# Odd expert tiles scattered into a second tensor, merged by one accumulating transfer

### Which function is being tuned?

```python
xn2 = _layernorm(x, norm2_w, norm2_b).reshape(-1, C)        # 1152 x 192
logits = xn2 @ w_gate
top_vals, top_idx = jax.lax.top_k(logits, TOPK)             # 2 of 8
gates = jax.nn.softmax(top_vals, axis=-1)
gates_full = jnp.zeros((T, E), xn2.dtype).at[jnp.arange(T)[:, None], top_idx].add(gates)
def body(acc, p):
    w1, bb1, w2, bb2, g = p
    h = jax.nn.gelu(xn2 @ w1 + bb1, approximate=False)
    return (acc + g[:, None] * (h @ w2 + bb2), None)
moe_out, _ = jax.lax.scan(body, jnp.zeros_like(xn2), (W1, b1, W2, b2, gates_full.T))
return x + moe_out.reshape(Bx, Nx, C)
```

### What was edited?

The scatters of tiles 1, 3, 5, 7, 9 and 11 go to a second tensor in DRAM, odd_scratch, in a chain with a semaphore of its own; those of tiles 0, 2, ... 10 stay in the first chain. Ahead of scatter 12 one transfer on GpSimd's queue adds odd_scratch to the output, once both chains have landed so far, and scatter 12 waits for that transfer. From tile 12 on there is one chain as before. odd_scratch is cleared, and the spare rows of the output stored, early in the kernel from a cleared tile in SBUF; the memset and the store that did this late for the spare rows fall away. VectorE's wait for a free YG goes to the chain that the tile belongs to.

```diff
--- before.py
+++ after.py
@@ -38,6 +38,7 @@
 MT = (2 * TOK + E * 127) // 128
 FULL = 2 * TOK // 128
 PAIRED = FULL - 2
+APART = 12
 XW = 256 + E
 EPS = 1e-5
 FAR = -1e38
@@ -380,6 +381,9 @@
         base_stored = sem("base_stored")
         gathered = [sem(f"gathered{i}") for i in range(3)]
         scattered = sem("scattered")
+        odd_scattered = sem("odd_scattered")
+        zeroed = sem("zeroed")
+        merged = sem("merged")
         we_ready = sem("we_ready")
 
 
@@ -522,6 +526,7 @@
         WE = [rvw[:, 0:HID + HID // 2], fcarve(HID + HID // 2)]
         BIAS = [fcarve(HB) for _ in range(4)]
 
+        odd_dram = nc.dram_tensor("odd_scratch", [TOK + 128, C], F32).ap()
         v_dram = nc.dram_tensor("v_scratch", [TOK, NH * HW], F32).ap()
         xh_dram = nc.dram_tensor("xh_scratch", [TOK, XW], F32).ap()
 
@@ -569,6 +574,10 @@
             load("projw", PROJW[C1 + 1:128, 1, :], projw[C1 + 1:128, 1, :])
             load("gatew", GATEW[:, 0, :], gatew[:, 0, :])
             load("gatew", GATEW[0:C1, 1, :], gatew[0:C1, 1, :])
+            sp.wait_ge(warm_ready, 1)
+            sp.dma_start(odd_dram[:, :].rearrange("(p t) c -> p t c", p=128),
+                         O[:, 0, :].unsqueeze(1).to_broadcast([128, TILES + 1, C])).then_inc(zeroed, 16)
+            sp.dma_start(out[TOK:TOK + 128, :], O[:, 0, :]).then_inc(zeroed, 16)
             wo_seen = n_experts = 0
 
             def experts(upto):
@@ -629,20 +638,19 @@
             sp.dma_start(xh_dram[:, 256:XW].rearrange("(t p) e -> p t e", p=T), GF).then_inc(gates_stored, 16)
             sp.wait_ge(h_done, TILES)
             sp.dma_start(out[0:TOK, :].rearrange("(t p) c -> p t c", p=T), H[:, :, :]).then_inc(base_stored, 16)
+            sp.wait_ge(base_stored, 16)
             sp.wait_ge(index_ready, 1)
-            sp.dma_start(out[TOK:TOK + 128, :], O[:, 0, :]).then_inc(base_stored, 16)
-            sp.wait_ge(base_stored, 32)
             n_used = used(sp)
 
             def landed(a):
 
                 if a >= MT:
-                    sp.wait_ge(scattered, 16 * MT)
+                    sp.wait_ge(scattered, 16 * (MT - APART // 2))
                     return
                 with sp.If(n_used > a):
                     landed(a + 2)
                 with sp.Else():
-                    sp.wait_ge(scattered, 16 * a)
+                    sp.wait_ge(scattered, 16 * (a - APART // 2))
 
             landed(FULL)
 
@@ -711,13 +719,29 @@
                 pool.indirect_dma_start(XG[j % 3], None, xh_dram[:, :],
                                         bass.IndirectOffsetOnAxis(ap=IG[:, j:j + 1], axis=0)).then_inc(gathered[j % 3], 16)
 
+            def merge():
+
+                pool.wait_ge(odd_scattered, 16 * (APART // 2))
+                pool.wait_ge(scattered, 16 * (APART // 2))
+                pool.dma_start(out[0:TOK, :].rearrange("(p t) c -> p (t c)", p=128),
+                               odd_dram[0:TOK, :].rearrange("(p t) c -> p (t c)", p=128), accum_op=ALU.add, max_dma_last_dim=8192).then_inc(merged, 16)
+
             def scatter(j):
                 taken(pool, ("y", j))
                 if j == 0:
                     pool.wait_ge(index_ready, 1)
-                    pool.wait_ge(base_stored, 32)
-                else:
-                    pool.wait_ge(scattered, 16 * j)
+                    pool.wait_ge(base_stored, 16)
+                    pool.wait_ge(zeroed, 32)
+                if j < APART and j % 2:
+                    if j > 1:
+                        pool.wait_ge(odd_scattered, 16 * (j // 2))
+                    pool.indirect_dma_start(odd_dram[:, :], bass.IndirectOffsetOnAxis(ap=IS[:, j:j + 1], axis=0),
+                                            YG[j % 2], None, compute_op=ALU.add).then_inc(odd_scattered, 16)
+                    return
+                if j == APART:
+                    pool.wait_ge(merged, 16)
+                elif j:
+                    pool.wait_ge(scattered, 16 * (j // 2 if j < APART else j - APART // 2))
                 pool.indirect_dma_start(out[:, :], bass.IndirectOffsetOnAxis(ap=IS[:, j:j + 1], axis=0),
                                         YG[j % 2], None, compute_op=ALU.add).then_inc(scattered, 16)
 
@@ -726,6 +750,8 @@
             for j in range(0, PAIRED - 2, 2):
                 for k in (j + 5, j + 6):
                     gather(k)
+                if j == APART:
+                    merge()
                 scatter(j)
                 scatter(j + 1)
             n_used = used(pool)
@@ -1176,6 +1202,8 @@
             def weighted(p):
                 ps = full(dve, ("pv", p))[:, 0:NS * SW].rearrange("p (h x) -> p h x", x=HW)
                 ch.step(dve.reciprocal(RI[:, p % 2, :], ps[:, :, HD]))
+                if p == 0:
+                    dve.wait_ge(zeroed, 32)
                 if p >= 2:
                     full(dve, ("ot", p - 2))
                 freed(TTR(O[:, p % 2, :].rearrange("p (h d) -> p h d", h=NH), ps[:, :, 0:HD],
@@ -1300,7 +1328,6 @@
             ch.step(RED(EJ[:, :], EJC[:, :, :], AX.X, ALU.add))
             ch.step(TS(EJI[0:T, :], EJ[:, :], float(E - 1), None, ALU.min))
             ch.then(TS(USED[0:T, :], END[:, E - 1:E], 1.0 / 128, None, ALU.mult))
-            ch.then(dve.memset(O[:, 0, :], 0.0))
 
             ps = full(dve, ("list",))
             TS(IG[:, :], ps[:, 0:MT], -1.0, 0.0, ALU.add, ALU.max).then_inc(list_ready, 1)
@@ -1331,7 +1358,11 @@
                     weights(j + 2)
                 dve.wait_ge(gate_taken, j + 1)
                 if j >= 2:
-                    dve.wait_ge(scattered, 16 * (j - 1))
+                    odd = min(j - 1, APART) // 2
+                    if (j - 2) % 2 and j - 2 < APART:
+                        dve.wait_ge(odd_scattered, 16 * odd)
+                    else:
+                        dve.wait_ge(scattered, 16 * (j - 1 - odd))
                 e = dve.value_load(EJI[0:1, j:j + 1], min_val=0, max_val=E - 1)
                 if j:
                     taken(dve, ("y", j - 1))
```

### What did one profiled run look like?

One profiled execution on the slowest core, in us unless ns is written; L12 is line 12 of the kernel. 1 busy time (PEld: TensorE's weight loads), 2 busy tenths in 40 slices (PEclk: granted clock), 3 DMA queues, 4 the chain that ended last, 5 costly groups with the idle time before them and its releaser, 6 DMA issues.

```text
span 338.8 us, 7332 instructions
## 1 busy us (share of the span) xinstructions
PE 304.0 (90%) x2495; PEld 257.4 (76%) x2495; DVE 198.4 (59%) x529; ACT 187.2 (55%) x491; POOL 82.6 (24%) x88
## 2 busy tenths in 40 slices
PE   8997996689698999999988999999999999999940
PEld 5985784467467696859766788798999999999930
DVE  0734998797997663145666888876244444444240
ACT  1044444924669647668778997224655555555420
POOL 9710002000000102010100001113345666666332
PEclk9999999959979999999999999999999999999995
DMA  7990000000000069169713343223123333333222
GB/s 218 359 319 10 0 3 0 1 0 2 0 0 0 0 216 333 38 175 291 231 45 82 86 116 126 80 61 103 46 41 56 57 56 57 51 53 52 28 28 23
DMA packets 24112, 29.18 MB, mean 86 GB/s; under 512 B 6138, under 2 KB 19818, under 8 KB 24074
## 3 DMA queue, kind: packets, MB, share of 16 engines
q1 hardware_dynamic: 20186, 23.87, 23.5%
q0 software_dynamic: 3888, 4.81, 9.1%
HBM read 23.56 MB, written 5.11 MB: 85 GB/s over the span
## 4 chain that ended last, share of the span: by engine, by line
PE 52%; DVE 14%; DMA 10%; ACT 9%; issue 7%; SPq 3%; POOL 2%; POOLq 1%; DVEq 0%; ACTq 0%
PE banks L1666 7%; DMA out<-ffn 6%; PE banks L1637 6%; PE banks L1505 5%; PE banks L1389 5%; PE banks L1395 4%; PE banks L1390 4%; PE banks L1646 3%; PE banks L1398 2%; ACT patch L901 2%; PE banks L1472 2%; DMA patch<-in_xp 2%; PE banks L1473 2%; PE banks L1549 1%; PE banks L1561 1%
## 5 line engine op out<-in xcount | busy, mean ns | idle before, releaser
L689 POOL TENSOR_TENSOR rs<-va,consts 128x4 f32<-128x4 f32 (+3 forms) x16 | 14.6, 914 | 187.3 <-DVE va L1040 99.3
L972 ACT ACTIVATE ffn<-banks,ffn 128x128 f32<-128x128 f32 x120 | 33.1, 376 | 29.8 <-PE banks L1646 24.4
L721 POOL DMA_INDIRECT out<-ffn x20 | 32.4, 1622 | 37.0 <-DMA out<-ffn 27.5
L1666 PE MATMUL banks<-arena,ffn 128*128 x240 | 41.1, 327 | 0.0
L1666 PEld LDWEIGHTS banks<-arena,ffn 128*128 128x128 f32 x240 | 38.7, 190 | 0.3 <-issue 0.2
L711 POOL DMA_INDIRECT vs<-xh_scratch,ffn x21 | 21.2, 1010 | 18.6 <-issue 8.2
L791 ACT ACTIVATE ht<-banks,chans 128x256 f32<-128x256 f32 (+3 forms) x32 | 16.9, 584 | 10.1 <-PE banks L1445 9.8
L1505 PE MATMUL banks<-rvw,ffn 128*128 128x192 f32 x108 | 19.2, 328 | 1.1 <-ACT ffn L872 1.1
L1338 DVE TENSOR_SCALAR kvrw<-patch,ffn 128x192 f32 x20 | 6.6, 329 | 22.8 <-issue 13.3
L1430 PEld LDWEIGHTS banks<-arena,patch 128*128 128x128 f32 x108 | 17.8, 190 | 1.9 <-issue 1.0
L1430 PE MATMUL banks<-arena,patch 128*128 128x192 f32 x108 | 19.0, 329 | 0.2
(11 more groups left out here) (233 smaller groups left out, 701.3 us busy)
## 6 DMA issues: line engine op xcount, KB each, us to landing
arena<-in_w SPq DMA_DIRECT2D x8, 576.0 KB, 7.6
patch<-in_xp SPq DMA_DIRECT2D x8, 384.0 KB, 6.2
arena<-in_w1a SPq DMA_DIRECT2D x8, 384.0 KB, 7.0
vs<-v_scratch SPq DMA_DIRECT2D x24, 114.8 KB
arena<-in_w1b SPq DMA_DIRECT2D x16, 96.0 KB, 5.8
out<-h SPq DMA_DIRECT2D x1, 864.0 KB
ffn<-in_kfw SPq DMA_DIRECT2D x1, 768.0 KB, 7.8
patch<-in_b SPq DMA_DIRECT2D x1, 768.0 KB, 4.5
```

The costliest lines, as they stand in the source:

```text
L721: pool.indirect_dma_start(out[:, :], bass.IndirectOffsetOnAxis(ap=IS[:, j:j + 1], axis=0), YG[j % 2], None, compute_op=ALU.add).then_inc(s ...
L972: ins = A(HST[j % 2][:, 128 * m:128 * (m + 1)], ps[:, 128 * (m % 3):128 * (m % 3 + 1)], ACT.Gelu, bias=BIAS[j % 4][:, m:m + 1])
L1666: ins = mm(ps[:, 0:C], HST[j % 2][:, 128 * k:128 * (k + 1)], W2[:, bass.ds(e, 1), C * k:C * (k + 1)], start=(k == 0), stop=(k == HB - 1))
```

### What were the times without the change?

| what | value |
|---|---|
| time, median of 3 runs (lowest to highest) | 339.16 us (338.88 to 339.6) |
| span of the profiled execution | 338.8 us |
| PE (TensorE) busy | 304.0 us, 90% |
| DVE (VectorE) busy | 198.4 us, 59% |
| ACT (ScalarE) busy | 187.2 us, 55% |
| POOL (GpSimd) busy | 82.6 us, 24% |
| scatters (line 721) | 20, 32.4 us on GpSimd, 1,622 ns each |
| idle time of GpSimd ahead of scatters that a landing scatter ended | 27.5 us, 10 times |
| TensorE busy from 320 to 330 us, and from 330 us on | 5.75 us, 0 us |

### What happened to the run time?

Slower: a run takes 2.4% more time than it did.

The changed kernel takes 348.0 us (median of 4; 347.24 to 348.28) against 339.04 us (median of 4 runs of the kernel before): 1.0239 times as long, with a 95% interval of 1.0202 to 1.0276.

A forecast was written before the change was run, and what follows sets the result against it. The scatter chain from tile 12 on was taken to set the end; merge issue near 299.4 plus 6.5 to 7 us starts scatter 12 about 3.9 us late, spacing unchanged, giving 343.0 us, range 340.2 to 348.0.

The forecast's parts named there:

- the end is the start of scatter 12 plus a fixed chain: Expert stage, from tile 12 on: the scatter chain, not TensorE, sets the end; time moves as scatter 12's start moves.
- with the same spacing: Last chain: scatters 12 to 19 stay one chain spanning 30.78 us, as in the kernel before.
- two chains have little to win: Before scatter 12: the free run can't be used fully; 3.2 us is left for the merge to break even.
- TensorE paces gather 18: Ahead of the merge: gather 18 waits for VectorE to take gate 15, ending at 298.04 whatever the scatters do.
- When the merge is issued: GpSimd's order: behind gather 18, with 1 us for that gather and 0.3 between, issued near 299.4.
- scatter 11 was expected to be issued near 293.3: End of the two chains: scatter 11 issued near 293.3 instead of 298.11, landing near 297.
- What the merge costs: Between merge issue and scatter 12: moving 0.88 MB with accumulation, taken as 6.5 to 7 us.
- The prediction's own two parts: Merge transfer: 5.7 us for 55 KB per engine at 9.8 GB/s, plus about 2 us to land.
- clearing the second tensor is free: Early in the kernel: the clearing falls behind the loads and costs nothing.
- the later start of scatter 12: Start of the last chain: scatter 12 starts near 306.5 instead of 302.61, about 3.9 us late.
- the friendlier row: Merge price: the plain load of 768 KB that took 4.5 us to land.

### Why the direction was right and the size less than half

Here a scatter is the indirect transfer by which GpSimd adds one gated tile to the output, a gather the one that fetches the tokens of a tile, and the merge the transfer that adds the second tensor to the output ahead of scatter 12.

**The cause.** The kernel is 9.0 us slower (6.9 us in a single later execution) mainly because scatter 12 (the first to wait for the merge), and with it the last chain of eight scatters, has to wait for the merging transfer. With the merge left out and the two chains kept the kernel took 338.98 us, the time of before (ratio 1.0004, 0.9979 to 1.0028); with a single chain of scatters and the merge ahead of scatter 12 it took 347.25 us. Counted from the same work of TensorE, scatter 12 starts 6.7 us later than before, which is that wait, and the eight scatters from 12 to 19 span 32.73 us instead of 30.78, 2.0 us whose cause stays open.

**That the end is the start of scatter 12 plus a fixed chain** was the frame of the prediction. Its first half held: with the merge in a kernel of one chain, with the merge as a plain copy, and with the merge ahead of the two gathers that precede it, scatter 12 started 8.2, 3.3 and 4.2 us later than before, and the time was 8.2, 2.9 and 4.3 us longer. The second half, "with the same spacing", was a step that failed: it left out 2.0 us. In the changed kernel the landings of scatters 14 and 17 take 4.85 and 4.32 us, and 4.79 and 4.61 us in a second profile of it, while its others take 3.4 to 3.8 us. What made these four late is not settled; the last section has what the profiles show of it.

**That two chains have little to win** held. The prediction read that TensorE paces gather 18, the one ahead of the merge, whatever the scatters do. Before, the chain needed 4.46 us a tile ((293.67 - 249.05) / 10 between the starts of scatters 0 and 10) and TensorE delivers one each 4.375 us (8.75 a pair), so the chain had fallen back by little when scatter 12 came.

```profile
249.05 1.63 POOL L721 DMA_INDIRECT out<-ffn  x1 [1.82 <-DVE ffn L1340]
...
293.67 1.62 POOL L721 DMA_INDIRECT out<-ffn  x1 [0.30 <-issue]
```

Without the merge scatter 12 started only 1.2 us earlier than before, and the time didn't change.

**When the merge is issued** was read within half a microsecond: 299.4 us on the clock of the profile before, measured 298.69 us in an execution that ran 1.21 us ahead there, which is 299.90. VectorE takes the gate of tile 15, gather 18 follows, and the merge stands behind it:

```profile
296.51 0.15 DVE L1349 COPY ffn<-vs 128x1 f32 x1 [1.08 <-issue]
```

The gather begins at 297.46 and the merge where it ends, at 298.69. Its place in this order costs 1.05 us: with the merge ahead of the two gathers it was issued that much earlier, counted from the same work of TensorE. That kernel took 343.27 us, but the rest of its gain lies in a merge of 7.94 us and in a last chain that was not stretched. One reading was off and cost nothing: scatter 11 was expected to be issued near 293.3, and came at 293.36 in the execution that ran 1.21 us ahead, so 1.3 us later, but still landed ahead of the gather that held the merge.

**What the merge costs** is the term that was most mis-sized: 6.5 to 7 us from its issue to the start of scatter 12, measured 9.43 us, and 8.00 us in a second profile of the changed kernel. The prediction's own two parts, 5.7 us for moving and 2 us to land, add to 7.7 us; it then took less, beside a plain load of 768 KB that lands in 4.5 us. The same view of the kernel before lists another plain load of that size at 7.8 us:

```profile
ffn<-in_kfw SPq DMA_DIRECT2D x1, 768.0 KB, 7.8
```

A plain copy of the 864 KB in the place of the merge does land in 5.2 us, and that kernel is 2.9 us slower than the one before; accumulating makes it 7.1 to 8.6 us in four profiles. In the packet records the 128 packets of 6,912 bytes take 0.59 to 0.61 us each when they accumulate and 0.31 us when they copy, and the whole stream 5.0 to 5.6 against 3.5 us. The two parts were near: 5.7 us was estimated for that stream, and for the 2 us to land, for which the prediction had no row, the four profiles show 1.6 to 1.8 us from issue to the first packet, and three of them 0.3 to 0.4 us from the last packet to the landing. What its sum left out is the 0.8 us from the landing to the scatter, and one late completion: in the first profile of the changed kernel 15 of the 16 increments of the merge's semaphore are in 7.12 us after the issue and the last comes at 8.63, 1.9 us behind the last packet of data; in the second all are in by 7.20.

The Trainium skill, DMA: Bandwidth & Descriptors, section "Anatomy of one DMA — SWDGE (gpsimd) path", fits a transfer from this queue as 2.0 us plus the bytes at 436 GB/s. For 884,736 bytes that is an estimate of 4.0 us. No run here agrees: the copy from DRAM to DRAM landed after 5.2 us, the accumulating one after 7.1 to 8.6 us, and the measurement decides.

**That clearing the second tensor is free** held: the kernel without the merge still clears it (960 KB, landed in 4.9 us early on) and is no slower than before.

**The sum.** Predicted was 3.9 us for the later start of scatter 12. Measured is 6.7 us for that start (2.3 us from the longer merge, 9.43 against the 7.1 us between the forecast issue at 299.4 and scatter 12 at 306.5; 0.5 us from its later issue), 2.0 us for the stretched landings and 0.1 us at the end: 8.8 us on the profiles, 9.0 us on the times. So two steps failed, the price of the merge and the unchanged spacing behind it. In the second profile, with 8.00 us for the merge and the same stretch, the sum is 7.5 us.

### What carries over to other kernels?

Splitting a chain of dependent transfers pays about the gap between the chain's pace and that of what feeds it; read both periods first (4.46 against 4.375 us a tile here, 1.2 us won over twelve tiles) before paying for a step that joins the halves. A joining step that the next link waits for lies on the path with its whole length, from its place in the issuing engine's order to the restart of the chain, and an accumulating transfer is not priced by a copy of the same bytes. When a sum is made of rows, take the sum, and count the restart behind a landing: trimming it towards the friendlier row lost 0.6 us here and the restart 0.8 us, of 4.9 us that the profiles lie above the forecast. The 2.0 us of stretched landings stood in no row of the kernel before.

### What did the runs show of the hardware?

Instruction loads coincide with late landings on the chain that everything waits for. In the window of scatter 14 of the changed kernel, from its issue to its landing, one of 16 KB is recorded on queue 8, and the GB/s in 40 slices show a thin tail after the main stream:

```profile
GB/s 0 0 0 173 35 35 35 173 69 35 69 69 69 104 104 69 69 0 51 44 69 126 132 299 89 63 19 0 0 0 6 13 13 6 13 0 0 0 0 0
...
q8 instruction: 1, 0.02, 1.2%
```

The window from 320.4 to 321.5 us of the same kernel holds that tail alone, 9 packets, of which 8 are rows, a sixteenth of the scatter's 128, and the last is a completion:

```profile
DMA packets 9, 0.01 MB, mean 6 GB/s; under 512 B 1, under 2 KB 9, under 8 KB 9
```

Where no load fell in the window, as for scatter 14 of the kernel with the merge in a single chain, there is no tail, and the landing took 3.59 us instead of 4.85:

```profile
GB/s 0 0 0 0 187 93 47 140 187 47 47 140 47 140 47 93 93 0 140 47 0 0 0 0 59 59 59 68 144 119 119 187 119 102 43 9 0 0 0 0
```

Scatter 17 has the same load and tail, as have both scatters in the second profile of the changed kernel. When the load falls seems to matter. Of the 56 scatters 12 to 19 in the seven profiles, these four alone have a 16 KB load that begins 2.1 to 2.8 us after the issue, while the rows move; those with a load that begins before 1.5 us or after 3.3 us land after 3.4 to 3.8 us, but for one. In the single-chain kernel, for example, scatter 17 has one at once after its issue, ahead of the stream, and a second when the rows are done, and lands after 3.50 us without a tail. The exception speaks against reading this as the only cause: in the kernel without the merge scatter 12 landed after 4.13 us, with a tail that came ahead of the load. Nor do the loads account for the merge: its late completion in the first profile came as such a load ended, but the second profile has a load at the same 6.62 us after the issue, and there the merge was not held. That the loads cause the late rows is read from their coincidence in time and was not tried by an experiment of its own.

The Trainium skill, Runtime: NRT & Kernel Launch, section "Instruction fetch mechanics", says that each sequencer fetches its instructions in 16 KiB blocks through a DMA queue of its own, and that this cost is mostly hidden. The trace agrees on the size; on a chain of scatters the four late landings, 0.8 to 1.2 us each over the usual 3.5 to 3.7 us, were not hidden, if the loads are what made them late.
